# The last query/key/value tile of a post-norm layer reordered to key, value, query, and the fold's work moved between engines

## The chip, the cores and the metric

The kernel runs on all 8 cores of one Trainium2 chip; each core computes two of the 16 sequences by itself. The metric is device time in microseconds (us) of the slowest core; lower is better.

## The reference

x has the shape 16 x 1024 x 512, float32. For each sequence:

```
q, k, v = split(x @ Wqkv.T + bqkv)              # 512 each, 16 heads of 32
q, k = rope(rmsnorm(q) * gq), rope(rmsnorm(k) * gk)
qf, kf = relu(q), relu(k)
vk = sum over tokens of [v, 1] (x) kf           # per head: 33 x 32
attn = (qf @ vk.T)[:32] / ((qf @ vk.T)[32] + 1e-6)
x = layernorm(x + rmsnorm(attn @ Wout.T + bout) * gout)
x_prev = x shifted by one token
r = sigmoid((mu_r * x + (1 - mu_r) * x_prev) @ W_r.T)
k = (mu_k * x + (1 - mu_k) * x_prev) @ W_k.T
x = layernorm(x + r * (relu(k)**2 @ W_v.T))
```

The attention is linear: nothing of a sequence can be attended to before the sum `vk` over all of its 1024 tokens is there.

## The kernel before

**Tiles and slots.** A core has 2048 tokens in 16 tiles of 128, eight per sequence (TB = 8, LAST = 15). The program of each engine is written out slot by slot, s = 0 to 32, with counting semaphores between engines; nothing is scheduled at run time, and each engine works strictly in its own order. In slots 0 to 15 tile s gets its key, query and value products (`k_product`, `q_product`, `v_product`, 12 matmuls each: float32 is split into a high and a low part, and three of the four partial products are taken). The bias is written into the PSUM bank ahead of a product. Squares are summed by ScalarE (`k_squares`, `q_squares`), the gain and the rotary parts come from VectorE (`k_gain`, `k_parts`), the rotation's sum and the RMS power from GpSimd (`k_rotate`, `q_rotate`, `qk_rms`; the last waits for both sums), the features from ScalarE (`k_features`). `kv_product(s)` adds tile s into `vk` in `psum_kv`.

**The fold.** When a sequence's eight tiles are in, `take_kv` copies the blocks of `vk` out, `fold_transposes` transposes them, `sums_diag` makes four diagonal matrices of the sums of the features, `sums_broadcast` spreads these over the partitions by a matmul, and `fold_product` multiplies `vk` into the output weights (four products, one per bank, by plain float32 matmuls). `fold_high` and `fold_low` split the result. Sequence 0 folds around slots 8 and 9, sequence 1 in slot 16.

**Attention, lag of 9.** Tile n = s - 9 is attended to in slot s: `q_denominator`, `q_scale`, `q_transposes`, `q_high`/`q_low`, `o_bias`, `o_product`. One slot later `o_norm`, the residual and the first layer norm follow (`o_squares`, `o_rms`, `residual`, `h_stats`, `inverse_std`, `y_write`). In slot n + 12 `y_transpose` and `y_leave` write y to DRAM in blocks of 32 x 32 (four DMAs a tile), and `y_return` reads it back transposed (four DMAs a tile, eight a block).

**Mixing, slots 16 to 32.** Blocks b of two tiles. GpSimd takes differences of neighbouring tokens (`token_before`, `difference`), VectorE mixes (`mixed(b, 0..3)` for the key, `4..7` for the receptance), ScalarE and VectorE/GpSimd split high and low (`mixed_high`, `mixed_low`), then `key_product`, `receptance_product`, `key_act`, `key_low`, `value_product`, `gate_of`, `gated`, and the second layer norm. The attention of tiles 7 to 15 goes on beside it. The weights of receptance and value are cast on chip (`mix_w_high`, `receptance_low`, `mix_w_low`). In slot 16 VectorE's order is `o_norm(6)`, `q_low(7)`, `y_transpose(4)`, `sums_diag(1)`, `mixed`, and so on to `fold_low(1)` and `q_scale(8)`.

**SyncE** issues every DMA in one order: in slot 15 the rest of x for tile 6, the four receptance weights, `y_leave(3)`, and the eight returns of block 0; in slot 16 the value weights, `y_leave(4)` and the returns of block 1.

**Memory.** The query/key/value stage and the mixing stage use the same area of SBUF, cut twice; `yT`, the mixes and the gates lie over the inputs, biases and rotary parts.

TensorE's order around the last tile of a sequence, and at the start of the mixing stage:

```
for s in range(2, MIX_START): k_product(s); [s == 9: fold_product(0)]; q_product(s);
    q_transposes(n); kv_product(s - 1); v_product(s); o_product(n);
    [s == 8: fold_transposes(0); sums_broadcast(0)]
slot 16: q_transposes(7); kv_product(15); o_product(7); fold_transposes(1); sums_broadcast(1);
    fold_product(1); key_product(0, 0..1); receptance_product(0)
```

## Time and profile before

| | |
|---|---|
| median of 3 runs | 381.05 us (379.68 to 381.15) |
| the profiled execution | 380.62 us |
| its span, slowest core (0) | 378.8 us |
| spans of the other cores | 375.5 to 377.7 us |
| TensorE busy | 350.5 us (93%) |
| VectorE busy | 275.3 us (73%) |
| GpSimd busy | 210.1 us (55%) |
| ScalarE busy | 203.8 us (54%) |

A row of the trace names an instruction by its line, engine (PE is TensorE, DVE is VectorE, ACT is ScalarE, POOL is GpSimd, SPq is SyncE's DMA queue), operation and tiles. L388, L390 and L391 are the three matmuls of `product`, whatever it computes; `area` is any tile of the shared area. L907 is `sums_diag`, L955 `o_norm`, L991 VectorE's `mixed_low`, L983 `mixed`, L886 the second rotary part, L865 `x_low`, L445 `sums_broadcast`, L460 `fold_product`, L601 the squares, L676 `take_kv`, L597 `mix_w_high`, L718 the last instruction of `key_act`, L1219 `difference`, L317 `y_return`, L355 the receptance weights.

### The profile page before, as it was taken

To read this page: it belongs to the slowest core of one execution; us is meant where nothing else is said; L and a number is where in the kernel's file an instruction comes from. 1 tells how busy PE (TensorE), PEld (TensorE's weight loads), DVE (VectorE), ACT (ScalarE), POOL (GpSimd) and SP (SyncE) were. 2 spreads that over 40 slices of the span, in tenths; PEclk is the share of its full clock that TensorE was granted. 3 is DMA by queue.
4 is the path that set the end of the run, shared out by engine and by line. 5 is a ranking of instruction groups with operands and counts; after the bars stand their busy time and mean duration, and the time that the engine had idled before them with its cause. 6 is when DMAs were issued, how large, how long until landed. Compare 5 with 4: busy or idle time off the path is not lost. (4 is left out here: it accounts for less than half of the span.)

```text
span 378.8 us, 6403 instructions; the slowest of 8 cores (375.5 to 378.8 us)
## 1 busy us (share of the span) xinstructions
PE 350.5 (93%) x2159; PEld 285.5 (75%) x2159; DVE 275.3 (73%) x458; ACT 203.8 (54%) x399; POOL 210.1 (55%) x308
## 2 busy tenths in 40 slices
PE   5988999999999999999799999899899897999993
PEld 3866788887688888888557897786777786988973
DVE  2485666645779788987499987987897849684834
ACT  4755665456666566654667174183363473545351
POOL 1035555443336557655937287487477587647353
PEclk9998999999999999999899999999999999999997
DMA  7986111111101231145350052242331424232011
GB/s 203 323 250 169 29 29 29 30 28 55 57 1 57 58 83 29 50 144 114 116 110 0 26 112 69 68 104 73 67 99 57 84 86 93 74 85 57 30 55 55
DMA packets 54945, 30.83 MB, mean 81 GB/s; under 512 B 35584, under 2 KB 44416, under 8 KB 54912
## 3 DMA queue, kind: packets, MB, share of 16 engines
q1 hardware_dynamic: 54912, 30.42, 30.3%
q8 instruction: 17, 0.28, 0.3%
q14 instruction: 16, 0.13, 0.1%
HBM read 22.02 MB, written 8.39 MB: 80 GB/s over the span
## 5 line engine op out<-in xcount | busy, mean ns | idle before, releaser
L1151 POOL TENSOR_TENSOR area<-area 128x256 f32<-128x256 f32 x32 | 23.0, 740 | 57.0 <-DVE area L886 56.9
L1191 POOL TENSOR_SCALAR var_eps<-mean_var 128x1 f32<-128x1 f32 x32 | 10.0, 312 | 64.1 <-DVE mean_var L962 61.7
L388 PE MATMUL psum_q<-wa_hi,key_hi 128*128 128x256 f32 x128 | 37.6, 294 | 6.6 <-DVE wa_lo L991 6.6
L707 ACT ACTIVATE wa_hi<-area 128x512 fp32r<-128x512 f32 x32 | 19.6, 627 | 37.3 <-DVE area L983 37.3
L390 PE MATMUL psum_q<-wa_lo,key_hi 128*128 128x256 f32 x128 | 36.9, 289 | 0.0
L388 PE MATMUL psum_v<-wa_hi,area_r 128*128 128x512 f32 (+1 forms) x92 | 36.9, 401 | 0.0
L391 PE MATMUL psum_q<-wa_hi,key_lo 128*128 128x256 f32 x128 | 36.9, 288 | 0.0
L983 DVE SCALAR_TENSOR_TENSOR area<-area,mu 128x256 f32<-128x256 f32 x64 | 33.3, 576 | 3.7 <-POOL area L1219 3.7
L390 PE MATMUL psum_v<-wa_lo,area_r 128*128 128x512 f32 (+1 forms) x92 | 35.5, 386 | 0.0
L391 PE MATMUL psum_v<-wa_hi,area_r 128*128 128x512 f32 (+1 forms) x92 | 35.4, 385 | 0.0
L388 PE MATMUL psum_k<-wa_hi,area_r 128*128 128x512 f32 x64 | 27.5, 429 | 5.8 <-DVE wa_lo L856 3.2
L727 ACT ACTIVATE y<-h_sum,shift,inv_std 128x512 f32<-128x512 f32 x16 | 13.1, 818 | 36.3 <-POOL shift L1199 36.3
L388 PEld LDWEIGHTS psum_q<-wa_hi,key_hi 128*128 128x128 f32 x128 | 25.2, 197 | 8.0 <-issue 7.9
L1151 POOL TENSOR_TENSOR q_ring<-area 128x256 f32<-128x256 f32 x32 | 24.5, 786 | 9.5 <-DVE area L886 9.5
L388 PE MATMUL psum_o<-fold_hi,qT_hi 128*128 128x512 f32 x64 | 25.7, 402 | 2.8 <-ACT psum_o L605 2.8
L1186 POOL TENSOR_TENSOR h_sum<-h_sum,x_res 128x512 f32<-128x512 f32 x16 | 23.6, 1473 | 8.3 <-DVE h_sum L955 8.3
L1224 POOL TENSOR_TENSOR area<-area,y 128x512 f32<-128x512 f32 x15 | 22.8, 1518 | 9.3 <-DVE area L1003 9.3
L388 PE MATMUL psum_k<-wa_hi 128*128 128x512 f32 x64 | 25.5, 398 | 1.5 <-POOL wa_lo L1235 1.5
L955 DVE SCALAR_TENSOR_TENSOR h_sum<-psum_o,rms,gain_o 128x512 f32<-128x512 f32 x16 | 12.0, 751 | 20.3 <-POOL rms L1180 20.3
L391 PE MATMUL psum_k<-wa_hi,area_r 128*128 128x512 f32 x64 | 26.5, 414 | 0.0
L390 PE MATMUL psum_k<-wa_lo,area_r 128*128 128x512 f32 x64 | 26.4, 412 | 0.0
L996 DVE TENSOR_TENSOR area_r<-area,area_r 128x512 fp32r<-128x512 f32 x16 | 17.3, 1080 | 11.8 <-ACT area L718 11.8
(170 smaller groups left out, 1080.7 us busy)
## 6 DMA issues: line engine op xcount, KB each, us to landing
area<-x_T SPq DMA_DIRECT2D x16, 256.0 KB, 2.9
x_res<-x SPq DMA_DIRECT2D x16, 256.0 KB, 2.7
y_mid<-y_blocks SPq DMA_DIRECT2D x64, 64.0 KB
area<-y_mid SPq DMA_DIRECT2D x64, 64.0 KB, 2.6
out<-area SPq DMA_DIRECT2D x15, 256.0 KB, 2.0
y<-w_kqv SPq DMA_DIRECT2D x8, 256.0 KB, 6.3
y<-w_ffn SPq DMA_DIRECT2D x6, 256.0 KB, 9.9
q_ring<-w_kqv SPq DMA_DIRECT2D x4, 256.0 KB, 8.7
```

The costliest lines, as they stand in the source:

```text
L388: nc.tensor.matmul(psum, lhs_hi(c), rhs_hi(c), start=(c == 0 and not onto), stop=False, skip_group_check=onto)
L390: nc.tensor.matmul(psum, lhs_hi(c), rhs_lo(c), start=False, stop=False, skip_group_check=onto)
L391: last = nc.tensor.matmul(psum, lhs_lo(c), rhs_hi(c), start=False, stop=(c == KC - 1), skip_group_check=onto)
L707: nc.scalar.activation(hi[:, c:c + 2], mix[:, c:c + 2], ACT.Copy).then_inc(a_m, 1)
L727: nc.scalar.activation(dst, src, ACT.Identity, bias=shift[:, place, n:n + 1], scale=inv_std[:, place, n:n + 1]).then_inc(done, 1)
L955: nc.vector.scalar_tensor_tensor(out=h_sum[:, n % 2, :], in0=psum_o[:, :], scalar=rms[:, n, SO:SO + 1], in1=gain_o[:, :], op0=ALU.mult, op ...
L983: nc.vector.scalar_tensor_tensor(out=(mix_k, mix_r)[i // KC][:, c], in0=diff[:, c], scalar=mu[:, 1 - i // KC, c:c + 1], in1=yT[:, b % 2, c ...
L996: nc.vector.tensor_tensor(uT_lo[:, 2 * i:2 * i + 2], act_u[:, i], f32(uT_hi[:, 2 * i:2 * i + 2]), ALU.subtract).then_inc(d_ul, 1)
L1151: last = nc.gpsimd.tensor_tensor(parts[0][:, :, side], parts[1][:, :, side], parts[2][:, :, 1 - side], ALU.add)
L1186: nc.gpsimd.tensor_tensor(h_sum[:, n % 2, :], h_sum[:, n % 2, :], x_res[:, n % 2, :], ALU.add) \
L1191: nc.gpsimd.tensor_scalar(var_eps[:, place, n:n + 1], mean_var[:, place, n, 1:2], LN_EPS, None, ALU.add).then_inc(eps_added, 1)
L1224: nc.gpsimd.tensor_tensor(z[:, t % 2, :], z[:, t % 2, :], y[:, t % Y_RING, :], ALU.add).then_inc(p_z, 1)
```

## The change

The last tile's products come in the order key, value, query, and its kv product follows them at once, ahead of tile 6's output product; the key's RMS power no longer waits for the query's sum of squares. The fold's matmuls change places with products: those of sequence 0 all lie in slot 9, those of sequence 1 come before tile 7's output product. ScalarE makes the diagonals instead of VectorE. The return of y's block 0 is issued ahead of the receptance weights, and the value weights come right behind these, a slot sooner. The area is cut in another order, and the waits that protect it move to single mixes. VectorE's, ScalarE's and GpSimd's orders of slots 9, 15 and 16 follow.

```diff
 # area: cut order
+        k_cos, k_sin = cut([P, D]), cut([P, D])
         bias_kqv = cut([P, 3, D])
+        k_rot, k_feat = cut([P, D]), cut([P, D])
+        q_cos, q_sin = cut([P, D]), cut([P, D])
         gain_kq = cut([P, 2, D])
-        q_cos, q_sin, k_cos, k_sin, k_rot, k_feat = (cut([P, D]) for _ in range(6))
 # SyncE: y_return
                 elif b == 1:
-                    sp.wait_ge(a_pk, TILES)
-                    sp.wait_ge(a_pq, TILES)
+                    sp.wait_ge(p_kr, TILES)
...
+                if s == MIX_START - 1:
+                    for t in range(BT):
+                        y_return(t)
                 if s == TILES - 1:
                     sp.wait_ge(d_qs, REC_AFTER)
                     for c in range(KC):
                         sp.dma_start(rec_stage[c], mix_weights(0, c)).then_inc(rec_in, 16)
-                if s == MIX_START:
-                    sp.wait_ge(t_kv, TILES)
-                    sp.wait_ge(p_qr, TILES)
                     for c in range(KC):
                         sp.dma_start(val_stage[c], mix_weights(2, c)).then_inc(val_in, 16)
                 if within(s - Y_LAG, TILES) is not None:
                     y_leave(s - Y_LAG)
-                if s == MIX_START - 1:
-                    for t in range(BT):
-                        y_return(t)
 # TensorE, slots 3 to 15 (slots 3 to 8 and 10 to 14 as before)
+                elif s == TB + 1:
+                    fold_transposes(0)
+                    sums_broadcast(0)
+                    q_product(s)
+                    fold_product(0)
+                    kv_product(s - 1)
+                    q_transposes(n)
+                    v_product(s)
+                    o_product(n)
...
+                else:
+                    q_transposes(n)
+                    kv_product(s - 1)
+                    v_product(s)
+                    q_product(s)
+                    kv_product(s)
+                    o_product(n)
 # TensorE, slot 16
                     q_transposes(n)
-                    kv_product(TILES - 1)
-                    o_product(n)
                     fold_transposes(1)
                     sums_broadcast(1)
                     fold_product(1)
+                    o_product(n)
 # ScalarE
+            def sums_diag(seq):
+                act.wait_ge(a_kd, seq + 1)
+                act.wait_ge(out_in, 4 * 16)
+                need(act, t_ks, seq)
+                for c in range(KC):
+                    last = nc.scalar.activation(k_diag[:, c], ident[:, :], ACT.Copy, scale=kv_sums[:, seq, c:c + 1])
+                last.then_inc(a_dg, 1)
...
+                if s == LAST:
+                    o_bias(n)
+                    q_high(n)
+                    for c in (0, 1):
+                        mix_w_high(rec_hi, rec_stage, rec_in, a_rec, c)
+                    v_take(s)
+                    k_features(s)
+                    y_write(m)
+                    q_squares(s)
+                    take_kv(1)
+                    sums_diag(1)
+                    break
                 if s == TB + 1:
+                    take_transposes(0)
+                    take_sums(0)
+                    q_squares(s)
                     for c in range(KC):
                         fold_high(0, c)
...
                 if s == TB:
                     take_kv(0)
-                    take_transposes(0)
-                    take_sums(0)
-                if s == TILES - 1:
-                    act.wait_ge(t_k, TILES)
-                    for c in range(KC):
-                        mix_w_high(rec_hi, rec_stage, rec_in, a_rec, c)
-            v_take(TILES - 1)
-            k_features(TILES - 1)
+                    sums_diag(0)
 # ScalarE, slot 16
                     o_squares(m)
                     q_high(n)
-                    o_bias(n)
-                    take_kv(1)
                     take_transposes(1)
                     mixed_high(0, 0)
                     take_sums(1)
+                    o_bias(n)
                     mixed_high(0, 1)
+                    for c in (2, 3):
+                        mix_w_high(rec_hi, rec_stage, rec_in, a_rec, c)
+                    mixed_high(0, 2)
+                    mixed_high(0, 3)
                     o_squares(n)
                     for c in range(KC):
                         fold_high(1, c)
-                    mixed_high(0, 2)
-                    mixed_high(0, 3)
 # VectorE: mixed(b, i)
+                if b == 0 and i == 2:
+                    dve.wait_ge(a_kf, TILES)
+                elif b == 0 and i == KC:
+                    dve.wait_ge(t_kv, TILES)
+                    dve.wait_ge(p_qr, TILES)
 # VectorE, slots (in slot 9 q_denominator(0), q_scale(0) move from the start to here)
                 k_gain(s)
                 k_parts(s)
+                if s == LAST:
+                    q_scale(n + 1)
+                    h_stats(m)
+                    q_low(n)
+                    q_gain(s)
+                    q_parts(s)
+                    break
...
-                if s == TB:
-                    sums_diag(0)
 # VectorE, slot 16
-                    o_norm(m)
-                    q_low(n)
-                    y_transpose(s - Y_LAG)
-                    sums_diag(1)
                     for i in range(KC):
                         mixed(0, i)
-                    for i in range(PAIRS):
-                        mixed_low(0, i)
+                    q_low(n)
+                    o_norm(m)
+                    mixed_low(0, 0)
+                    mixed_low(0, 1)
                     for i in range(KC, 2 * KC):
                         mixed(0, i)
                     h_stats(m)
-                    fold_low(1)
+                    y_transpose(s - Y_LAG)
                     q_denominator(n + 1)
                     q_scale(n + 1)
+                    fold_low(1)
 # GpSimd: slot 15 (last_k_rms and last_q_rms are qk_rms for one column each), slot 16
+                if s == LAST:
+                    last_k_rms()
+                    k_rotate(s)
                 if m is not None:
                     inverse_std(0, m, d_mv, p_ve, p_is)
                     mean_shift(0, m, p_is, p_sh)
...
-                    receptance_low(0)
-                    q_rotate(TILES - 1)
-                    o_rms(m)
                     token_before(0)
                     difference(0, 0)
                     difference(0, 1)
+                    last_q_rms()
+                    o_rms(m)
+                    q_rotate(TILES - 1)
+                    receptance_low(0)
                     residual(m)
```

## Rows read from the trace of the kernel before

**Rows 1.** The spans of the cores: span, mean granted TensorE clock.

```profile
core 0: 378.8 us, clock 0.981
```

**Rows 2.** Waits of TensorE, whole span: us in total, times, longest.

```profile
PE psum_q L388 <- DVE wa_lo L991: 6.6, 4, 2.2
...
PE psum_o L388 <- ACT psum_o L605: 2.8, 1, 2.8
...
PE psum_k L445 <- DVE k_diag L907: 0.8, 1, 0.8
```

**Rows 3.** Stretches, core 0: length, busy time per engine, granted clock, DMA share, GB/s.

```profile
185.00:190.00 5.00, 3.27 (x9) 2.62 (x10) 4.13 (x6) 1.77 (x6) 4.86 (x7) 0.72 0.67 225
190.00:195.00 5.00, 4.17 (x15) 2.44 (x14) 4.69 (x8) 2.34 (x5) 2.35 (x2) 0.93 0.56 107
```

**Rows 4.** The same stretch on core 5.

```profile
185.00:190.00 5.00, 3.38 (x16) 2.59 (x16) 4.33 (x5) 1.58 (x5) 5.00 (x5) 1.00 0.69 214
```

**Rows 5.** Waits of TensorE on core 5, 90 to 225.

```profile
PE psum_k L445 <- DVE k_diag L907: 2.4, 1, 2.4
```

**Rows 6.** VectorE in time, 165 to 226: start, us, instruction, [idle before].

```profile
175.95 0.68 DVE L886 TENSOR_TENSOR area<-psum_k,area 128x512 f32<-128x512 f32 x1
...
187.84 4.60 DVE L907 TENSOR_SCALAR k_diag<-ident,kv_sums 128x128 f32<-128x128 f32 x4 [0.67 <-ACT kv_sums L677]
...
208.66 0.74 DVE L955 SCALAR_TENSOR_TENSOR h_sum<-psum_o,rms,gain_o 128x512 f32<-128x512 f32 x1
...
209.92 1.40 DVE L924 SCALAR_TENSOR_TENSOR q_prod<-q_ring,k_sum 128x512 f32<-128x512 f32 x1
...
216.77 1.26 DVE L991 TENSOR_TENSOR wa_lo<-area,wa_hi 128x512 fp32r<-128x512 f32 x2
```

**Rows 7.** VectorE in time, 226 to 258.

```profile
243.43 1.26 DVE L991 TENSOR_TENSOR wa_lo<-area,wa_hi 128x512 fp32r<-128x512 f32 x2
```

**Rows 8.** TensorE in time, 165 to 226.

```profile
170.97 0.39 PE L388 MATMUL psum_k<-wa_hi,area_r 128*128 128x512 f32 x1
...
173.69 0.39 PE L388 MATMUL psum_q<-wa_hi,area_r 128*128 128x512 f32 x1
...
180.18 0.39 PE L388 MATMUL psum_o<-fold_hi,qT_hi 128*128 128x512 f32 x1
...
192.58 1.10 PE L445 MATMUL psum_k<-k_diag,ones 128*128 128x512 f32 x2 [0.83 <-DVE k_diag L907]
...
197.06 0.28 PE L390 MATMUL psum_q<-wa_lo,key_hi 128*128 128x256 f32 x1
...
202.69 0.40 PE L388 MATMUL psum_k<-wa_hi 128*128 128x512 f32 x1
```

**Rows 9.** TensorE in time, 84 to 116.

```profile
94.87 1.12 PE L445 MATMUL psum_q<-k_diag,ones 128*128 128x512 f32 x2 [0.81 <-DVE area L886]
```

**Rows 10.** VectorE in time, 84 to 116.

```profile
92.75 0.88 DVE L907 TENSOR_SCALAR k_diag<-ident,kv_sums 128x128 f32<-128x128 f32 x4 [1.00 <-ACT kv_sums L677]
```

**Rows 11.** ScalarE in time, 165 to 226.

```profile
186.52 1.10 ACT L676 ACTIVATE kv_diag<-psum_kv 32x128 f32<-32x128 f32 x4
...
194.79 0.59 ACT L601 ACTIVATE squares<-psum_o 128x512 f32<-128x512 f32 x1
...
198.68 2.18 ACT L597 ACTIVATE wa_hi<-area 128x512 fp32r<-128x512 f32 x4
...
204.29 0.61 ACT L718 ACTIVATE area<-area 128x512 f32<-128x512 f32 x1
```

**Rows 12.** GpSimd in time, 165 to 226.

```profile
203.58 2.80 POOL L1219 TENSOR_TENSOR area<-area 128x512 f32<-128x512 f32 x2
```

**Rows 13.** The DMA queue of SyncE in time, 160 to 226.

```profile
171.82 5.32 SPq L317 DMA_DIRECT2D area<-y_mid  x8
```

**Rows 14.** VectorE in time, 148 to 165.

```profile
159.25 1.01 DVE L865 TENSOR_TENSOR area_r<-area,area_r 128x512 fp32r<-128x512 f32 x1
```

**Rows 15.** Landing of the receptance weights (L355).

```profile
DMA to landing us min/median/max: 3.2/3.5/5.3
```

More of the change, by code:

```diff
@@ L230, in postnorm_layer @@
         p_ms, p_rms = sem("p_ms"), sem("p_rms")
+        p_km, p_kl = sem("p_km"), sem("p_kl")
         a_kf = sem("a_kf")
[L233 to L234 removed]
+        a_kd, a_dg, t_kvT, t_ks, a_kvT, a_ks = (
+            sem(n) for n in ("a_kd", "a_dg", "t_kvT", "t_ks", "a_kvT", "a_ks"))
         t_n, a_n, d_n = sem("t_n"), sem("a_n"), sem("d_n")
@@ L664, in k_features @@
                 act.wait_ge(p_kr, s + 1)
-                act.wait_ge(p_rms, s + 1)
+                if s < LAST:
+                    act.wait_ge(p_rms, s + 1)
+                else:
+                    act.wait_ge(p_kl, 1)
                 need(act, t_kv, s)
@@ L900, in k_parts @@
                 times_cos_sin(k_cos[:, :], k_sin[:, :], psum_k[s % 2][:, :], s, d_kp)
-            def sums_diag(seq):
-                dve.wait_ge(a_kd, seq + 1)
-                dve.wait_ge(out_in, 4 * 16)
-                need(dve, t_ks, seq)
-                for c in range(KC):
-                    last = nc.vector.tensor_scalar(k_diag[:, c], ident[:, :], kv_sums[:, seq, c:c + 1], None, ALU.mult)
-                last.then_inc(d_dg, 1)
             def fold_low(seq):
```

64 lines of the change are left out of this document (39 added, 25 removed).

## The prediction

> **What bounds the kernel now.** The spans come first: core 0 is the slowest, at 378.8 us [rows 1]; its execution took 380.62 us, 0.43 us under the shown median of 381.05, and the sum starts from 380.62. The waits of TensorE come next [rows 2]. Its idle time has two kinds: single waits where a sequence is folded (2.8 us for the output bias, 0.8 us for the diagonals), and a wait that comes back in the mixing stage, 6.6 us in four times, for VectorE's xk_lo (L991). In the stretches [rows 3] VectorE is busy for 4.69 of 5 us at 190 to 195. Last, the engines in order of time [rows 6, 7]: from the diagonals at 187.84 to the mixes behind 216.77 no row of VectorE has a wait ahead of it but one of 0.3 us, and its L991 comes at 216.77 and again at 243.43, a block of 26.66 us later. TensorE needs less for a block (the L991 waits show it), so from 187.84 on a microsecond counts where it is taken from VectorE's order. Before tile 15 has ended TensorE is the bound: its products follow one another without a gap.
>
> The granted clock is not the price of the gap. Core 0 has 0.72 at 185 to 190 (behind the 2.8 us of idle time it is at 1.2 GHz for a part), core 5 has 1.00 (2.4 GHz) there [rows 3, 4]; but core 5 then waits 2.4 us for the diagonals where core 0 waits 0.8 [rows 2, 5]. What the clock takes, the wait gives back, and I count nothing for it.
>
> **Sequence 0 (tiles 8 and 9).** Transposes and sum broadcast move from behind tile 8's value product to behind tile 9's key product, one product later (2.72 us, two starts in [rows 8]). The query parts of tile 8 that they wait for end 0.81 us after they are asked for now [rows 9], so that wait goes. The diagonals leave VectorE, where they took 0.88 us [rows 10]. The fold product follows the query product and has 2.7 us more for its inputs. Late next is the first output product: the last of fold_low's four subtractions ends some 1.3 us after the fold's last product, and behind it stand k_bias(10), o_bias(0), q_high and q_low, about 0.6 us each: 3.7 us, while TensorE has kv, transposes and value product there, 180.18 - 173.69 - 2.72 = 3.8 [rows 8]. It holds by 0.1 us. Gain 0.8, bounds 0 and 0.9.
>
> **Last tile and fold of sequence 1.** All on the clock of the trace of before; the 0.8 is taken off at the end.
>
> TensorE, from [rows 8]: key product 170.97 to 173.7; transposes of tile 6, kv(14) and value product, 3.8, to 177.5; query, 2.7, to 180.2; kv(15), 0.4, to 180.6; output of tile 6, 2.8, to 183.4; transposes of tile 7 and of the fold, 0.55 each, to 184.5; broadcast and fold, 4.4 (192.58 to 197.0), to 188.9; output of tile 7, 2.7, to 191.6; both key products, 5.7 (197.0 to 202.69), to 197.3. The receptance product, at 202.69 now, could start 5.4 us sooner. Its inputs:
> - kv(15), needed at 180.2. k_parts(15) end at 176.6 [rows 6]; the rotation on GpSimd takes 1.4 (the pow of last_k_rms ahead of it is through by 175.8, its sum being there at 174.6), then 0.7 of ScalarE: 178.8. Cover 1.4 us. The value is taken by 178.1.
> - The broadcast, needed at 184.5. kv(15) ends at 180.6, the query's squares at 181.0; taking kv, 1.10 [rows 11] and 0.2 for the sums, to 182.3; then the diagonals on ScalarE. No row has such an instruction. Its nearest are the four copies of 32x128 in 1.10 us and four casts of 128x512 in 2.18 us [rows 11]; under zero is excluded, because this is new work for ScalarE. I take 1.1, by the short ones: 183.4. With 2.18 it is 184.5, still no wait.
> - The output of tile 7, needed at 188.9: o_norm(6) ends near 186.0, the bias at 186.9. The 2.8 us wait goes, since the fold stands before it.
> - The receptance product needs the last fold_low. VectorE: xk_lo's second half at 188.2, mix_r's four 1.7, statistics 0.8, transposition 0.6, denominator 2.7 (with q_prod at 1.40, as beside GpSimd [rows 6]), scale 1.2, fold_low 2.4: 197.6. Late by 0.3, bound 4 (the port rival below).
>
> Behind fold_low VectorE wants key_act, so ScalarE sets the rest. From the squares of tile 7's output to the end of key_act it takes 10.1 us now (194.79 to 204.90) with two casts of mix_r in it that move ahead, 1.1 by the like, and 0.2 us idle: 8.8 [rows 11]. From 191.7 that is 200.5. So key_low(0, 1) comes near 200.9 with its start, two weight halves 1.2, low part 0.6: o_norm(7) at 202.7 instead of 208.66 [rows 6], 5.9 us sooner. Beside them run GpSimd's differences of block 1, 2.80 us now [rows 12], whose returned y lands near 202 (below); one weight half can wait for them, 0.7 us. I take 5.2, so L991 comes at 211.6 instead of 216.77. TensorE's key product of block 1 then comes 5 us sooner, and its own slack (some 1.5 us of wait a block, of the 6.6) holds small lags. Bounds of this term: 2.7 (rival 1) and 7.5 (rival 4).
>
> **What is moved on SP's queue.** At tile 15 the eight returns of y (5.32 us of issuing [rows 13]) now stand ahead of the receptance weights, and eight weight loads stand together. They can start at 163.5, since xT_lo(15) ended at 160.3 [rows 14]: returns to 168.8, receptance weights to 170.5, value weights to 172.2. After their issue the receptance weights landed in 3.2 to 5.3 us [rows 15]: 175.8 at the latest. ScalarE casts the first two from 175.6, in front of v_take at 177.6: cover 0.7 us there, and 1.4 more before kv(15) is late. y_leave(3) is issued at 172.2, 3 us later, and nobody waits for it before y_return(3). y_transpose(4) moves behind the statistics, so y_leave(4) comes near 191.5, and the returns of block 1, queued behind it, land near 202. The differences of block 1 start at 203.58 now [rows 12]; in the new time GpSimd could take them from 198, but the mixes need them only near 207. Cover 3 us. On GpSimd, last_k_rms is one more pair of small instructions (0.9 us) in idle time; q_rotate(15), receptance_low and residual(6) lose rank, and the last weight part ends near 193.3, 4 us before the receptance product.
>
> **Memory.** The new cut of the area lets yT's second half wait for the rotated key only, and moves the waits for k_feat, kv and the rotated query to single mixes; by the times above (178.8, 180.6, and 186.4 for the query) none is late for mix_r at 188.2. Nothing.
>
> **Sum.** 380.62 - 0.8 - 5.2 = 374.6 us.
>
> **Rivals.**
> 1. *The port takes part of it.* VectorE instructions with both inputs in SBUF last longer beside GpSimd: q_prod 1.40 us, and the diagonals 4.60 [rows 6] instead of 0.88 [rows 10]. After the change mix_r's four, q_prod and scale lie beside residual and three weight parts. If each mix waits 0.9 as well, and one more does, fold_low ends near 202; key_low and the weight halves follow, and o_norm(7) is at 206: 2.7 us gained, 380.62 - 0.8 - 2.7 = 377.1. For it: GpSimd has 6.5 us in a row there. Against it: ScalarE holds VectorE until 199 to 200.5 anyway, so the first 1.3 us cost nothing, and no row shows a mix that waited.
> The Trainium skill, "SBUF — State Buffer", section "Who interferes with whom", says that one of VectorE and GpSimd holds the shared ports for its whole instruction while the other stands still, also where a VectorE instruction merely has two SBUF inputs and GpSimd reads. The diagonals' 4.60 us agree; the sum by this rule, with every mix held up, is 377.1, by the rows alone 374.6.
> 2. *Slower: the weights come too late.* Place: ScalarE's cast of receptance weights in front of v_take(15), behind which kv(15), the fold and all else stand. If the loads, now queued behind the returns, move only as fast as the returns are issued, 0.5 MB in 5.32 us [rows 13], the 2.6 MB of returns, receptance and value weights take 27 us from 163.5, and where all finish together, landing is at 190; casts end at 191.1, v_take at 191.7, against 178.1: 13.6 us, less 1.4 of cover: 12.2, so 380.62 - 6.0 + 12.2 = 386.8. It decides (slower than before) from a landing at 184. For it: eight loads together. Against it: four of the same loads landed in 3.2 to 5.3 us [rows 15].
> 3. *Nothing is gained in the mixing stage.* If the 26.66 us block is held by a chain that the change doesn't move (the returned y), only the 0.8 remains: 379.8. Against it: L991 at 216.77 ends a row of VectorE work from 187.84.
> 4. *More is gained:* all 5.9, and another 1.6 from small waits that go: 380.62 - 0.8 - 7.5 = 372.3.
>
> **Chances.** Forecast 0.60, own range 373.3 to 376.2; rival 1 0.17; rival 2 0.05; rival 3 0.08; rival 4 0.10. The three runs of before lie 1.5 us apart, so 0.5% (1.9 us) is about what can be told from no change. Faster: 0.60 + 0.17 + 0.10 = 0.87; same 0.08 (rival 3); slower 0.05 (rival 2). The range goes from 372.0 to 378.6: it holds the forecast, rival 1 and most of rival 4.
>
> **What would show it.** TensorE goes from the output of tile 6 into the fold without a wait over 0.3 us, and the wait ahead of tile 9 is gone. ScalarE's four diagonals take about 1.1 us. The receptance product waits under 1 us for fold_low. VectorE's first L991 of block 1 is 5.2 + 0.8 us sooner, at 210.8, and blocks of 26.66 follow. Wrong would be: a mix of over 0.5 us beside GpSimd (rival 1), ScalarE idle before its first receptance cast (rival 2), L991 near 216 (rival 3).

## The result, and the profile after

The changed kernel takes 378.51 us (median of 11 runs, 377.97 to 379.92) against 380.33 us for the kernel before in the same comparison (11 runs, 379.35 to 381.94): a ratio of 0.9953, 95% interval 0.9932 to 0.9974. It is faster, by 0.5%, where 374.6 us and 1.6% were forecast. The time lies at the upper end of the range (372.0 to 378.6), between the 377.1 of rival 1 (the port) and the 379.8 of rival 3 (nothing gained in the mixing stage), and about as far from one as from the other.

Three distances, taken on all eight cores of each profiled execution, split the time. **K** runs from the first matmul of tile 8's key product to that of tile 15's (written k(15) from here on), and holds what happens to sequence 0. **J** runs from k(15) to VectorE's first `xk_lo` of block 1 (`xk_lo` is the low part of the key's mix; L991 before, L1022 after), and holds the junction between the two stages. **End** is the rest of the span. What comes ahead of tile 8 is start-up: tile 15's key product begins anywhere from 167.78 to 170.97 us on the eight cores of before and from 167.41 to 169.09 after, and this noise, more than the change, decides which core is slowest. Medians, with the extremes of the cores:

| us | K | J | end | span |
|---|---|---|---|---|
| before | 86.26 | 45.81 (45.79 to 46.96) | 161.94 | 376.90 (375.50 to 378.80) |
| after | 85.90 | 45.06 (44.32 to 45.48) | 161.93 | 375.65 (374.70 to 376.20) |
| gain measured | 0.36 | 0.75 | 0.0 | 1.25 |
| gain predicted | 0.8 | 5.2 | 0 | 6.0 |

The two gains make 1.1 us; the two median times lie 1.8 us apart, and the interval of the ratio, 0.0026 to 0.0068 of 380.33, is 1.0 to 2.6 us. So the question is where 4.45 us of J went.

The slowest core after is core 7. Its page, and the waits of TensorE over its whole span (us in total, times, longest), stand against [rows 1, 2]:

```profile
PE 348.0 (93%) x2159; PEld 283.1 (75%) x2159; DVE 275.2 (73%) x450; ACT 206.5 (55%) x407; POOL 212.4 (56%) x310
```

```profile
PE psum_q L388 <- DVE wa_lo L1022: 5.8, 4, 2.2
PE psum_k L388 <- DVE fold_lo L939: 4.9, 1, 4.9
```

The waits of 2.8 us for the output bias and 0.8 for the diagonals are gone, and so is the 0.8 ahead of tile 9. One new wait of 4.9 us stands in their place: the receptance product of block 0 waits for the last `fold_low`, the low part of the folded weights. On the other cores it is 4.7 to 5.0. VectorE in time on core 7 (start, us, instruction, idle before) shows what made fold_low late; k(15) begins at 168.83 there:

```profile
181.11 1.66 DVE L1014 SCALAR_TENSOR_TENSOR area<-area,mu 128x256 f32<-128x256 f32 x4
...
184.16 2.92 DVE L1022 TENSOR_TENSOR wa_lo<-area,wa_hi 128x512 fp32r<-128x512 f32 x2
187.01 5.83 DVE L1014 SCALAR_TENSOR_TENSOR area<-area,mu 128x256 f32<-128x256 f32 x4
...
196.57 1.42 DVE L969 SCALAR_TENSOR_TENSOR q_scaled<-q_ring,den 128x512 f32<-128x512 f32 x1
...
199.71 0.67 DVE L939 TENSOR_TENSOR fold_lo<-psum_k,fold_hi 128x512 fp32r<-128x512 f32 x1
...
204.19 0.74 DVE L981 SCALAR_TENSOR_TENSOR h_sum<-psum_o,rms,gain_o 128x512 f32<-128x512 f32 x1
207.41 0.69 DVE L975 TENSOR_TENSOR qT_lo<-psum_t,qT_hi 128x512 fp32r<-128x512 f32 x1 [2.48 <-ACT qT_hi L722]
...
214.31 1.26 DVE L1022 TENSOR_TENSOR wa_lo<-area,wa_hi 128x512 fp32r<-128x512 f32 x2
```

The first row is mix_k, the key's four mixes, in 1.66 us. The row at 187.01 is mix_r, the receptance's: the same instruction four times on the same shapes, and it takes 5.83. Ahead of it the pair of xk_lo takes 2.92, where the pair of block 1 in the last row takes 1.26. GpSimd in time, same core, is what differs:

```profile
184.80 1.73 POOL L1284 TENSOR_TENSOR wa_lo<-y,wa_hi 128x512 fp32r<-128x512 f32 x1
186.50 1.74 POOL L1238 TENSOR_TENSOR h_sum<-h_sum,x_res 128x512 f32<-128x512 f32 x1
188.19 1.49 POOL L1284 TENSOR_TENSOR wa_lo<-y,wa_hi 128x512 fp32r<-128x512 f32 x1
189.64 2.91 POOL L1284 TENSOR_TENSOR wa_lo<-q_ring,wa_hi 128x512 fp32r<-128x512 f32 x2
```

From 184.80 to 192.55 it runs the residual and four weight parts without a gap, and they are longer too: 1.5 to 1.7 us each, where one alone takes 1.30 (e9 and e10 below). mix_k stood beside small instructions only. So each mix of mix_r seems to have waited out about one GpSimd instruction; e1 below tests it. The Trainium skill, "SBUF — State Buffer", section "Who interferes with whom", has this as an exclusive lock on a port pair that VectorE and GpSimd share, for which a VectorE instruction with two SBUF inputs and a GpSimd instruction that reads SBUF contend. The traces agree: 1.66 against 5.83 us.

What follows the late fold_low is seen on TensorE, the first matmul of the receptance product and the first transposes behind it:

```profile
200.49 0.76 PE L388 MATMUL psum_k<-wa_hi 128*128 128x512 f32 x1 [4.92 <-DVE fold_lo L939]
...
205.74 0.63 PE L469 MATMUL psum_t<-ident,q_scaled 128*128 128x128 f32 x2
```

```profile
200.00:205.00 5.00, 4.51 (x11) 3.58 (x12) 4.75 (x8) 2.10 (x4) 0.00 (x0) 0.50 0.63 124
```

```profile
200.00:205.00 5.00, 4.46 (x14) 3.56 (x15) 4.80 (x8) 2.15 (x4) 0.19 (x1) 0.66 0.69 125
```

The two stretches are core 7 and core 0 (last three columns: granted clock, DMA share, GB/s). After 4.9 us of idling core 7 is granted 0.50, that is 1.2 GHz, for the whole stretch, and the product takes 205.74 - 200.49 = 5.25 us; before it took 2.75 on every core. Core 0 is back at 2.4 GHz sooner (0.66) and needs 4.30; its J is 44.32, the shortest, and core 7's 45.48 the longest. Most of that spread is the clock, but not all: on core 1 the product takes 4.41 and VectorE's wait behind it is 1.30, yet J is 45.19, because its q_prod then runs beside GpSimd's differences and takes 1.72 us instead of core 7's 0.83. The price of the slow product is passed on: q_low(8) needs the transposes behind it, and VectorE, free at 204.93, waits 2.48 us for them (row 207.41).

Over all cores the receptance product thus starts 31.67 us after k(15), where it started 31.72 us after it before: TensorE's whole advance, 5 us, went into the wait. VectorE's o_norm(7) is 2.33 us sooner (37.69 to 35.36); from there to `xk_lo` it takes 9.68 instead of 8.12, so 1.56 of it are given back.

Behind `xk_lo` nothing differs: block 1's stands at 214.31 and block 2's at 240.96, 26.65 us later as before [rows 7], and the end is 161.93.

### The profile page after: what moved, and what is told of

Same layout as the page of the kernel before. It is cut to its first block and busy times, and to the rows that moved or that the text cites. A ratio compares the mean times of both kernels' runs of the same rounds, so it can differ in the third digit from the quotient of the medians.

```text
span 376.2 us, 6404 instructions; the slowest of 8 cores (374.7 to 376.2 us)
## 1 busy us (share of the span) xinstructions
PE 348.0 (93%) x2159; PEld 283.1 (75%) x2159; DVE 275.2 (73%) x450; ACT 206.5 (55%) x407; POOL 212.4 (56%) x310
## 5 line engine op out<-in xcount | busy, mean ns | idle before, releaser
L388 PE MATMUL psum_q<-wa_hi,key_hi 128*128 128x256 f32 x128 | 36.6, 286 | 5.8 <-DVE wa_lo L1022 5.8
L1014 DVE SCALAR_TENSOR_TENSOR area<-area,mu 128x256 f32<-128x256 f32 x64 | 37.5, 640 | 3.6 <-POOL area L1275 3.6
L391 PE MATMUL psum_v<-wa_hi,area_r 128*128 128x512 f32 (+1 forms) x92 | 35.4, 385 | 0.0
L388 PE MATMUL psum_k<-wa_hi 128*128 128x512 f32 x64 | 26.6, 415 | 7.7 <-DVE fold_lo L939 4.9
L388 PE MATMUL psum_k<-wa_hi,area_r 128*128 128x512 f32 x64 | 26.1, 407 | 5.4 <-DVE wa_lo L890 3.9
L899 DVE TENSOR_TENSOR area_r<-area,area_r 128x512 fp32r<-128x512 f32 x16 | 12.2, 764 | 19.8 <-ACT area_r L603 19.8
L388 PE MATMUL psum_q<-wa_hi,area_r 128*128 128x512 f32 x64 | 25.9, 404 | 0.3 <-DVE wa_lo L890 0.3
L1027 DVE TENSOR_TENSOR area_r<-area,area_r 128x512 fp32r<-128x512 f32 x16 | 17.2, 1077 | 11.9 <-ACT area L744 11.9
L391 PE MATMUL psum_k<-wa_hi,wa_lo 128*128 128x512 f32 x64 | 25.9, 405 | 0.0
L390 PE MATMUL psum_k<-wa_lo,wa_hi 128*128 128x512 f32 x64 | 25.9, 405 | 0.0
```

The source lines that it names most:

```text
L388: nc.tensor.matmul(psum, lhs_hi(c), rhs_hi(c), start=(c == 0 and not onto), stop=False, skip_group_check=onto)
L390: nc.tensor.matmul(psum, lhs_hi(c), rhs_lo(c), start=False, stop=False, skip_group_check=onto)
L391: last = nc.tensor.matmul(psum, lhs_lo(c), rhs_hi(c), start=False, stop=(c == KC - 1), skip_group_check=onto)
L899: nc.vector.tensor_tensor(xT_lo[:, s % 2], xT_in[:, s % 2], f32(xT_hi[:, s % 2]), ALU.subtract) \
L1014: nc.vector.scalar_tensor_tensor(out=(mix_k, mix_r)[i // KC][:, c], in0=diff[:, c], scalar=mu[:, 1 - i // KC, c:c + 1], in1=yT[:, b % 2, c ...
L1027: nc.vector.tensor_tensor(uT_lo[:, 2 * i:2 * i + 2], act_u[:, i], f32(uT_hi[:, 2 * i:2 * i + 2]), ALU.subtract).then_inc(d_ul, 1)
```

## The experiments

All are edits of the changed kernel but e4 and e10, which are edits of the kernel before. The last four columns are medians over the cores, in us: from k(15) to the start of the receptance product, from k(15) to VectorE's o_norm(7), from there to `xk_lo` of block 1, and the sum J of these two (of medians, so it may be off by 0.1).

| run | edit | time, us | ratio to before, 95% | product | o_norm(7) | rest | J |
|---|---|---|---|---|---|---|---|
| before | | 380.33 | | 31.72 | 37.69 | 8.12 | 45.81 |
| after | | 378.51 | 0.9953 (0.9932 to 0.9974) | 31.67 | 35.36 | 9.68 | 45.06 |
| e1 | weight parts held until mix_r is done | 378.09 | 0.9926 (0.9901 to 0.9952) | 28.67 | 35.24 | 8.11 | 43.35 |
| e2 | fold_low ahead of denominator and scale | 378.56 | 0.9934 (0.9911 to 0.9958) | 28.36 | 35.38 | 8.34 | 43.72 |
| e3 | both | 376.17 | 0.9893 (0.9855 to 0.9931) | 28.02 | 34.76 | 8.11 | 42.87 |
| e4 | sequence 0's part alone | 379.71 | 0.9984 (0.9962 to 1.0006) | 31.72 | 37.68 | 8.12 | 45.80 |
| e5 | e3, differences of block 1 held as well | 375.09 | 0.9860 (0.9831 to 0.9890) | 28.02 | 33.05 | 8.45 | 41.51 |
| e6 | e9 and y's transposition sooner | 377.44 | 0.9915 (0.9892 to 0.9939) | 29.69 | 34.87 | 8.46 | 43.33 |
| e7 | diagonals back on VectorE | 379.01 | 0.9957 (0.9935 to 0.9978) | 31.78 | 35.49 | 9.49 | 44.98 |
| e8 | weights ahead of y's return | 378.38 | 0.9954 (0.9931 to 0.9978) | 31.66 | 35.35 | 9.64 | 45.00 |
| e9 | e5, first weight part sooner | 374.24 | 0.9842 (0.9820 to 0.9863) | 26.86 | 32.04 | 8.45 | 40.50 |
| e10 | before, GpSimd held beside diagonals and mixes | 382.30 | 1.0064 (1.0042 to 1.0086) | 33.35 | 40.07 | 8.11 | 48.17 |

Times of e1 to e4, e5 to e8, and e9 with e10 stand beside a before of 380.75, 380.21 and 380.19 us. Start-up moves single cores by more than most of these effects (in e1's profiled execution core 5 begins k(15) at 172.17, the middle core at 168.46), so the ratios are coarse and J is the finer measure. All rows below are of core 1 unless said.

### e1, e2, e3: is it the port, or VectorE's order?

e1 (GpSimd, slot 16):

```diff
-                    receptance_low(0)
                     residual(m)
-                    for c in range(1, KC):
+                    pool.wait_ge(d_m, 2 * KC)
+                    for c in range(KC):
                         receptance_low(c)
```

> The changed kernel, with GpSimd's residual(6) ahead of the receptance weights' low parts in slot 16 and all four of these held until the last mix of block 0 is done. Port theory (the four mixes of the receptance last 5.83 us instead of 1.67 because GpSimd holds a shared port, and this is what makes fold_low late): the four mixes take under 2.2 us together, TensorE's wait for fold_low in front of the receptance product falls from 4.9 to under 1.5 us, TensorE is granted its full clock in that product, and the kernel is 3 to 5 us faster than the changed one (about 374 us). Order theory (fold_low is late because the denominator and scale of tile 8 stand ahead of it, and GpSimd's work only moves): under 1 us. A rival on the other side: the low weights, held back, become what the receptance product waits for, and the wait keeps its 4 to 5 us under another name.

e2 (VectorE, slot 16):

```diff
+                    fold_low(1)
                     q_denominator(n + 1)
                     q_scale(n + 1)
-                    fold_low(1)
```

> The changed kernel, with VectorE's fold_low(1) ahead of denominator and scale of tile 8. Order theory: the wait for fold_low falls from 4.9 to about 1.4 us, the granted clock in the receptance product stays full, and 3 us are gained (about 375.5 us), although the four mixes still last 5.8 us. Port theory alone: fold_low comes some 3.5 us sooner here too, but key_low, weight halves and o_norm(7) follow it no sooner than now, since denominator and scale stand ahead of them; gained is only what VectorE later waits for TensorE (the 2.48 us at q_low(8)), and at most 1 us more.

e3 is both edits.

> Both edits together. If port and order are two causes of one wait, the wait for fold_low is gone with the first, and the second adds under 1 us: 373 to 374 us. If they are separate, both gains add up: 371 to 372 us. The bound by TensorE's own order is about 370.5 us.

mix_r in e1 and then in e2 (VectorE in time):

```profile
186.63 1.66 DVE L1014 SCALAR_TENSOR_TENSOR area<-area,mu 128x256 f32<-128x256 f32 x4
...
193.19 0.68 DVE L939 TENSOR_TENSOR fold_lo<-psum_k,fold_hi 128x512 fp32r<-128x512 f32 x1
```

```profile
186.91 5.82 DVE L1014 SCALAR_TENSOR_TENSOR area<-area,mu 128x256 f32<-128x256 f32 x4
```

GpSimd's weight parts and ScalarE's y_write in e1 (each a row of that engine in time):

```profile
191.43 3.00 POOL L1284 TENSOR_TENSOR wa_lo<-q_ring,wa_hi 128x512 fp32r<-128x512 f32 x2
```

```profile
195.79 0.81 ACT L753 ACTIVATE y<-h_sum,shift,inv_std 128x512 f32<-128x512 f32 x1 [1.58 <-POOL shift L1251]
```

Only GpSimd's order and timing were changed in e1, and mix_r falls from 5.83 to 1.66: that GpSimd's work beside it made it long is shown. That what they share is a port is the rule cited above; what the runs add is that fold_low, which reads one input from PSUM, keeps its 0.68 us (the second row of e1) beside the weight parts that run from 191.43 to 194.43. The section of the Trainium skill named above excepts instructions with at most one SBUF input, and this row agrees. In e2 mix_r is as slow as after. TensorE's waits at the receptance product, in e1, e2 and e3:

```profile
PE psum_k L388 <- POOL wa_lo L1291: 1.9, 1, 1.9
```

```profile
PE psum_k L388 <- DVE fold_lo L939: 1.6, 1, 1.6
```

```profile
PE psum_k L388 <- POOL wa_lo L1291: 1.1, 1, 1.1
```

With either edit 4.9 us become 1.6 to 1.9, the product starts 3 us sooner, and J falls by 1.7 (e1) and 1.3 (e2). The table says where: o_norm(7) stays at 35.2 to 35.4 in both, and nearly all of the gain is in the rest, 9.68 to 8.11 and 8.34, VectorE's wait for q_low(8) being gone. It is not the clock alone that is won back: on cores 1, 5 and 6 of e1 the product still takes 4.3 to 4.4 us, and the rest is 8.1 there too. Here a slow product cost something only where it also started late.

Why is o_norm(7) no sooner in e1? fold_low is done there 27.2 us after k(15) (31.55 on core 7 after), but now GpSimd itself is late. Held for 2.2 us, it makes its low part (L1291), behind the weight parts in its order, what TensorE waits for; ScalarE waits 1.58 us for GpSimd's shift (the row above), and key_act stands behind that; and GpSimd's differences of block 1 run at 200.10, as soon as y has landed, beside VectorE's low part and weight halves. So the 3 to 5 us that were expected of e1 did not come, nor the 3 us of e2's order theory: e2 gained only what VectorE had waited for at q_low(8), as its port branch says. Together the edits give 2.2, not 3.0, less than either branch of e3's expectation. What is left in e3 is that collision:

```profile
199.09 1.28 DVE L895 TENSOR_TENSOR wa_lo<-area,wa_hi 128x512 fp32r<-128x512 f32 x2
...
200.89 2.97 DVE L895 TENSOR_TENSOR wa_lo<-area,wa_hi 128x512 fp32r<-128x512 f32 x2
```

These are the two pairs of value weight halves (L895): 1.28, and 2.97, that is 1.7 more, beside GpSimd's differences of block 1. The prediction had allowed 0.7 us for such a wait. In the changed kernel itself the differences come too late to meet the halves.

### e5: the differences held too

e3, and on GpSimd:

```diff
                     if b + 1 < BLOCKS:
                         token_before(b + 1)
+                        if b == 0:
+                            pool.wait_ge(d_val, KC)
                         difference(b + 1, 0)
```

> Both edits of the third run, and GpSimd's two differences of block 1 held until VectorE's four low parts of the value weights are done. Measure: J, from the first matmul of the last key product to VectorE's first xk_lo of block 1, 45.8 us in the kernel before, 45.1 changed, 42.9 in the third run. Port theory: the second pair of weight halves, 2.97 us beside the differences, takes 1.3, VectorE's o_norm(7) comes 1.7 us sooner and J falls to about 41.2. Rival: the differences are late for the mixes of block 1 then, or VectorE waits for the residual behind them, and J stays near 42.9.

```profile
201.57 1.28 DVE L895 TENSOR_TENSOR wa_lo<-area,wa_hi 128x512 fp32r<-128x512 f32 x2
```

The pair is down to 1.28, o_norm(7) comes 1.7 us sooner, and J falls by another 1.36, to 41.51. TensorE still waits 1.3 us for GpSimd's low part.

### e9: the first weight part into GpSimd's idle time

e5, but with the hold of the weight parts cut differently:

```diff
                     difference(0, 1)
+                    receptance_low(0)
                     last_q_rms()
 ...
                     residual(m)
                     pool.wait_ge(d_m, 2 * KC)
-                    for c in range(KC):
+                    for c in range(1, KC):
```

> The fifth run with one more edit, the first low part of the receptance weights ahead of the query's RMS power (GpSimd is idle there for 1.6 us); y's transposition stays in slot 16, unlike in the sixth run, where VectorE waited 4.5 us in front of it for the store of the tile before. GpSimd's chain to the receptance product gets 1.3 us shorter. If GpSimd sets that product (it waits 1.27 us for GpSimd's low part in the fifth run), J falls from 41.5 to about 40.5 (the value that the prediction gave), and the time to about 374 us. If the moved part holds up q_rotate(15) or the first mixes, J stays at 41.5 or grows.

```profile
185.26 2.92 DVE L1022 TENSOR_TENSOR wa_lo<-area,wa_hi 128x512 fp32r<-128x512 f32 x2
188.11 1.66 DVE L1014 SCALAR_TENSOR_TENSOR area<-area,mu 128x256 f32<-128x256 f32 x4
...
200.71 1.28 DVE L895 TENSOR_TENSOR wa_lo<-area,wa_hi 128x512 fp32r<-128x512 f32 x2
201.91 0.74 DVE L981 SCALAR_TENSOR_TENSOR h_sum<-psum_o,rms,gain_o 128x512 f32<-128x512 f32 x1
...
210.36 1.26 DVE L1022 TENSOR_TENSOR wa_lo<-area,wa_hi 128x512 fp32r<-128x512 f32 x2
```

```profile
189.85 1.30 POOL L1284 TENSOR_TENSOR wa_lo<-y,wa_hi 128x512 fp32r<-128x512 f32 x1 [2.22 <-DVE area L1014]
191.11 2.56 POOL L1284 TENSOR_TENSOR wa_lo<-q_ring,wa_hi 128x512 fp32r<-128x512 f32 x2
```

GpSimd waits 2.22 us for mix_r, but now has one weight part less behind it, and TensorE has no wait over 0.6 us from 165 to 225 on any core; the receptance product takes 2.83 us and the granted clock is 1.00 from 190 to 205 on all eight. J is 40.50, 4.56 less than after, and o_norm(7) (row 201.91) leads `xk_lo` (210.36) by 8.45 us, with no wait between. Its J is the one that was forecast (40.6), but the orders are not: fold_low is done 1.9 us sooner than the prediction had it, because e2's edit is in it, and o_norm(7) 0.3 later, so that the agreement is in part a coincidence. It beats both kernels: 374.24 us, 374.24 / 378.51 = 0.989 of the changed kernel. The xk_lo pair is still 2.92, beside the residual.

### e6: y's transposition sooner

e9's edits, and VectorE's `y_transpose(4)` taken out of slot 16 and put between q_low and q_gain of the last tile, so that block 1's y returns earlier.

```diff
                     h_stats(m)
                     q_low(n)
+                    y_transpose(s + 1 - Y_LAG)
                     q_gain(s)
                     q_parts(s)
 ...
                     h_stats(m)
-                    y_transpose(s - Y_LAG)
```

> The edits of the fifth run, the first low part of the receptance weights moved ahead of the query's RMS power (where GpSimd is idle), and VectorE's transposition of y's tile 4 moved from slot 16 into VectorE's idle time before q_gain(15), so that y's block 1 is on its way some 10 us sooner. GpSimd's chain to the receptance product is 1.3 us shorter: TensorE's wait for its low part, 1.1 us, goes. J about 40.5 us, the time 373 us, 2.3 us under the third run's middle core. Rival: q_gain or the fold's matmuls are delayed by the moved work, J 42 or more.

```profile
180.32 0.71 DVE L998 STREAM_TRANSPOSE y_blocks<-y 128x512 f32<-128x512 f32 x1 [4.50 <-DMA y_mid<-y_blocks]
```

On core 5 VectorE stands still for 4.50 us: the buffer of the transposed y is free only when y_leave(3) has read it, and that store stands behind the returns and eight weight loads on SyncE's queue. q_gain, the query and the mixes are late behind it, and J is 43.33, 2.8 more than in e9; only one core, whose store was early, has 40.52. So the edit's price is a wait of its own: with the loads in their new order, y_transpose(4) has to stand about where the change put it.

### e7 and e8: the other parts of the change

e7 makes the diagonals on VectorE again (`tensor_scalar`, behind q_parts of the last tile, and in slot 8), all else as in the changed kernel:

```diff
-                    sums_diag(1)          # ScalarE, behind take_kv(1)
+                    sums_diag(1)          # VectorE, behind q_parts(15)
```

> The changed kernel with the diagonals of both sequences back on VectorE (behind the query parts of tile 15, where GpSimd is idle). If the move to ScalarE was worth the 4.60 us that they took, the kernel is as slow as before or slower, J over 48. If their place mattered and not the engine, they take 0.9 us here, J is 0.9 to 1 us longer than the changed kernel's 45.1, and the time is unclear from it.

```profile
182.39 0.86 DVE L931 TENSOR_SCALAR k_diag<-ident,kv_sums 128x128 f32<-128x128 f32 x4
...
188.41 5.83 DVE L1012 SCALAR_TENSOR_TENSOR area<-area,mu 128x256 f32<-128x256 f32 x4
```

0.86 us instead of 4.60 [rows 6], since nothing large runs on GpSimd at that place, and J stays (44.98 against 45.06). That is not only because the long wait hides it: mix_r is done 24.1 us after k(15), where it was 24.0 after. The gain at the diagonals came from where they stand, not from ScalarE. mix_r, which now stands beside GpSimd's long instructions as the diagonals did, takes 5.83 in e7 too.

e8 gives SyncE's queue its old order back: the receptance weights first, then y_leave(3), the returns of y behind it, and the value weights a slot later:

```diff
-                if s == MIX_START - 1:
-                    for t in range(BT):
-                        y_return(t)
                 if s == TILES - 1:
 ...
+                if s == MIX_START:
                     for c in range(KC):
                         sp.dma_start(val_stage[c], mix_weights(2, c)).then_inc(val_in, 16)
                 if within(s - Y_LAG, TILES) is not None:
                     y_leave(s - Y_LAG)
+                if s == MIX_START - 1:
+                    for t in range(BT):
+                        y_return(t)
```

> The changed kernel with SyncE's old order: receptance weights ahead of y's return of block 0 in slot 15, value weights in slot 16. The differences of block 0 then wait for y until about 180, 2 us later than the 177.9 of the changed kernel, and the first mixes with them. If that is on the path J grows by 1 to 2 us. If the 4.9 us wait of the receptance product hides it, J stays at 45.1. ScalarE's receptance casts stand 2 us sooner and gain nothing.

J is 45.00: the order of the loads is worth nothing here. On core 1 GpSimd waits 0.34 us for the returned y of block 0 in e8, and not at all after; ScalarE waits for the weights after, and not in e8. Neither reaches TensorE.

### e4: sequence 0 alone

The kernel before with the changed order of slots 8 and 9 only:

```diff
-                if s == TB + 1:
-                    fold_product(0)
-                q_product(s)
+                if s == TB + 1:
+                    fold_transposes(0)
+                    sums_broadcast(0)
+                    q_product(s)
+                    fold_product(0)
 ...
```

> The kernel before, with the order of slot 9 changed alone (transposes, broadcast and fold of sequence 0 placed behind the key and the query product; ScalarE and VectorE follow); the diagonals stay on VectorE. By the prediction's first term 0.8 us are gained: 379.5 us where before is 380.3, tile 9's wait for the query parts of tile 8 gone, the fold of sequence 1 as in the kernel before. If TensorE's slack is eaten later in the mixing stage, 0.

From tile 8's key product to tile 15's it takes 83.30 to 169.15, 85.85 us, on core 0, as in the changed kernel (85.90): the whole 0.4 us of K is this part's. The time, 0.9984 with an interval that reaches over 1, can't tell it from nothing. Its diagonals stayed on VectorE, 0.88 us, and the gain is the same. Half of the 0.8 is lost two products later. The first rows are TensorE's at the start of tile 0's output product, the first one of the kernel (changed kernel, core 7), then VectorE's low part that it needs:

```profile
105.48 0.39 PE L391 MATMUL psum_v<-wa_hi,area_r 128*128 128x512 f32 x1
106.01 0.50 PE L388 MATMUL psum_o<-fold_hi,qT_hi 128*128 128x512 f32 x1
```

```profile
105.27 0.69 DVE L975 TENSOR_TENSOR qT_lo<-psum_t,qT_hi 128x512 fp32r<-128x512 f32 x1 [1.15 <-ACT qT_hi L722]
```

The value product's last matmul starts at 105.48, the next one at 106.01 instead of 0.23 later: 0.3 us, because q_low ends only at 105.96, behind 1.15 us of waiting for ScalarE's query high.

### e10: the port freed in the kernel before

```diff
                     difference(0, 1)
+                    pool.wait_ge(d_m, 2 * KC)
                     residual(m)
```

> The kernel BEFORE the change with one edit: in slot 16 GpSimd waits until the eight mixes of block 0 are done before it goes on with residual(6) and the receptance weights' low parts 1 to 3. Port theory: VectorE's four diagonals, 4.60 us there, take 0.9, J falls from 45.8 by 2 to 3 us, and the time from about 380.5 to about 378, as far as the whole change of eight hundred lines' order brought it. Rival: the diagonals' 4.60 us are the instruction's own (four in a row), or GpSimd's later weights become what the receptance product waits for, and J stays within 0.5 of 45.8.

```profile
186.05 0.88 DVE L907 TENSOR_SCALAR k_diag<-ident,kv_sums 128x128 f32<-128x128 f32 x4 [0.67 <-ACT kv_sums L677]
...
191.20 1.67 DVE L983 SCALAR_TENSOR_TENSOR area<-area,mu 128x256 f32<-128x256 f32 x4
...
204.84 2.97 DVE L861 TENSOR_TENSOR wa_lo<-area,wa_hi 128x512 fp32r<-128x512 f32 x2
```

```profile
192.94 1.30 POOL L1186 TENSOR_TENSOR h_sum<-h_sum,x_res 128x512 f32<-128x512 f32 x1 [7.33 <-DVE area L983]
```

```profile
PE psum_k L388 <- POOL wa_lo L1235: 2.4, 1, 2.4
```

The diagonals fall from 4.60 to 0.88 with nothing changed but GpSimd's hold, so GpSimd's work beside them made them long. They read one 128x128 tile and a column of scalars, not two tiles. The kernel still gets 0.6% slower, J 48.17 against 45.81, and the expected gain of 2 to 3 us fell. It was lost in two ways, which the cores tell apart. On cores 1, 3 and 6 J is 46.65, 0.85 more than before: GpSimd now idles 7.33 us in a row, its residual and weight parts come late, TensorE waits 2.4 us for its low part, ScalarE waits 3.09 us for its shift with key_act behind it, and VectorE 0.84 us for key_act. The differences lengthen the second pair of weight halves (2.97) instead of the first. On the other five J is 48.1 to 48.2, and those 1.6 us more are the clock's. TensorE in e10 on core 0, then on core 1, behind the 2.8 us wait for the output bias (last three columns: granted clock, DMA share, GB/s):

```profile
185.00:190.00 5.00, 4.91 (x17) 3.98 (x18) 2.98 (x9) 1.11 (x5) 0.76 (x1) 0.66 0.67 197
```

```profile
185.00:190.00 5.00, 5.00 (x20) 3.35 (x21) 3.27 (x10) 2.55 (x8) 0.62 (x1) 1.00 0.66 196
```

Tile 7's output product takes 4.41 us on core 0 and 2.85 on core 1. Before, it was slow on six of eight cores, and the wait for the diagonals was shorter there by as much (0.8 us on core 0, 2.4 on core 5), as the prediction says. With the diagonals quick that wait is gone, and the slow product costs its full 1.6 us.

## Why the prediction missed

**The step that failed** is "mix_r's four 1.7", in the line of VectorE's work from xk_lo to fold_low. On core 7, counted from k(15), and on core 1 of e9 (k(15) at 169.89) where the port is free:

| us after k(15) | predicted | after | e9 |
|---|---|---|---|
| xk_lo done | 17.2 | 18.2 | 18.3 |
| mix_r done | 18.9 | 24.0 | 19.9 |
| fold_low done | 26.6 | 31.6 | 24.7 |
| o_norm(7) | 31.7 | 35.4 | 32.0 |
| `xk_lo` of block 1 | 40.6 | 45.5 | 40.5 |

mix_r took 5.83, 4.1 more, and xk_lo was done 1.0 later than the sum had; statistics to fold_low took 7.5, about as was assumed (7.7). fold_low is then 5.0 us late. In e1, with GpSimd's weight parts held, mix_r takes 1.66 and fold_low is done at 27.2: this step accounts for all but 0.6 us of fold_low's delay. TensorE was ready at 26.7 and waited 4.9; the sum had said 0.3 and named 4 as the bound. Behind it 1.3 us did cost nothing, as the argument against rival 1 had it, and o_norm(7) is 3.7 late, not 5.0. ScalarE's chain was late as well, for it waited for the mixes (below).

**What the sum didn't have** is the product behind the wait: 2.5 us longer on core 7, and with it VectorE's 2.48 us for q_low(8). Against that, o_norm to `xk_lo` otherwise took 10.12 - 2.48 = 7.6 instead of 8.9. Together 3.7 + 2.5 - 1.3 = 4.9, which is core 7's 45.5 - 40.6. "What the clock takes, the wait gives back" was read from the 2.8 us wait of before, where the wait for the diagonals followed; here no wait behind it gave it back, and e10 shows the same of the kernel before once the diagonals are quick.

**Rival 1 was right in its mechanism and too small.** It had every mix held up, for 0.9 us; they were held up for 1.04 each, and fold_low ended at 31.55 against its 31.0. Its o_norm(7) at 206, 35.0, was nearly met (35.4). Its 377.1 lacks the wait for q_low. Against it stood that no row showed a mix that waited. That holds for the rows that the prediction read, up to 258 us, but not for the trace of before. Seven of its 64 mixes, in blocks 5 to 7 and on every core, took 1.2 to 1.5 us. VectorE and then GpSimd in the trace of before, core 0:

```profile
314.41 3.47 DVE L983 SCALAR_TENSOR_TENSOR area<-area,mu 128x256 f32<-128x256 f32 x4
```

```profile
313.33 2.04 POOL L1219 TENSOR_TENSOR area<-area 128x512 f32<-128x512 f32 x2
315.33 1.47 POOL L1186 TENSOR_TENSOR h_sum<-h_sum,x_res 128x512 f32<-128x512 f32 x1
```

So a row was there that prices a mix beside GpSimd. In the stretch that was read stand the diagonals' 4.60 [rows 6], and a pair of weight halves beside GpSimd's differences [rows 12] that took 2.98 us where the next pair took 1.28:

```profile
203.95 2.98 DVE L861 TENSOR_TENSOR wa_lo<-area,wa_hi 128x512 fp32r<-128x512 f32 x2
```

In block 0 of before, the diagonals stood beside GpSimd's residual and weight parts; the change put mix_r in their place and left GpSimd's row of work where it was. Rival 1's chance should have been the larger, and the sum should have begun from it.

**What held.** TensorE runs without a wait over 0.3 us from the key product of tile 15 to the end of both key products. ScalarE's four diagonals, for which no row existed, took 1.28 us (1.1 taken, 2.18 the bound), and the receptance weights, some 2 us later than forecast, held up nothing that TensorE waits for (ScalarE in time, core 7):

```profile
175.30 1.15 ACT L612 ACTIVATE wa_hi<-y 128x512 fp32r<-128x512 f32 x2 [1.85 <-DMA q_ring<-w_ffn]
...
180.35 1.28 ACT L702 ACTIVATE k_diag<-ident,kv_sums 128x128 f32<-128x128 f32 x4
...
190.00 0.63 ACT L733 ACTIVATE wa_hi<-area 128x512 fp32r<-128x512 f32 x1 [3.53 <-DVE area L1014]
192.87 0.63 ACT L733 ACTIVATE wa_hi<-area 128x512 fp32r<-128x512 f32 x1 [2.24 <-DVE area L1014]
```

ScalarE idled 1.85 us ahead of its receptance casts, which by the prediction's own list would point to rival 2. But nothing that TensorE needed was late by it: v_take(15) began at 176.36, and kv(15) followed the query product at once. The last two rows are casts of mix_r that wait 3.53 and 2.24 us for mixes held at the port, with o_squares(7) and fold_high behind them: the mixes' delay goes through ScalarE too, and in e2, where only VectorE's order is changed, o_norm(7) stays at 35.4.

**Sequence 0** gave 0.36 and not 0.8: the diagonals and the wait ahead of tile 9 went as said, and the "holds by 0.1 us" at the first output product did not hold, by 0.3. The remaining 0.1 wasn't traced.

**In sum:** 6.0 predicted, 1.1 measured by K and J; of the 4.9 us missing, 4.45 are the junction and 0.44 sequence 0. Step by step e3, e5 and e9 win back 2.2, 3.55 and 4.56 us. These steps are more than the port undone: fold_low's new place and the sooner weight part are changes of order that the forecast didn't have, and e1, the hold alone, wins only 1.7, because it makes GpSimd late in its turn. By the table, 35.36 - 32.04 = 3.3 us of e9's gain lie ahead of o_norm(7), and 9.68 - 8.45 = 1.2 behind it, where VectorE had waited for the late and slow product.

## What to carry to other kernels

When VectorE's order is changed, lay each of its instructions that reads two SBUF tiles (or, as the diagonals, one and a column of scalars) beside what GpSimd runs at its new time, and price it at one GpSimd instruction more. A long row at the old place (here the diagonals) may belong to the place, and what is moved there inherits it. Before arguing that an instruction never waited, look for it in the whole trace, not only in the stretch that is being changed. If a wait of several microseconds on TensorE is left in a sum, price the next product at 1.2 GHz, and ask who waits for that. Holding GpSimd back pays only where its own work has slack: a hold gained 1.7 us of J in the changed kernel, and together with three changes of order and timing 4.6, while a longer one lost 0.85 us in the kernel before, and 2.4 on the cores where it also took away the wait that had hidden a slow clock.

## What the runs showed of the hardware

Both sides can get longer: beside the mixes GpSimd's 128x512 instructions take 1.5 to 1.7 us instead of 1.30, and a 128x256 mix 1.46 on average (5.83 / 4) instead of 0.42 (1.66 / 4). Beside the four diagonals of before, GpSimd's took 1.3 and were not longer; the diagonals alone paid.

How often the granted clock falls behind a wait of the receptance product differs over the runs. After 4.7 to 5.0 us all eight cores show 0.50 to 0.67 in the stretch 200 to 205 (after). After 2.4 to 2.5 us seven of eight show 0.66 to 0.87 (e10). After 1.7 to 1.9 us three of eight show less than 1.00 (e1, 195 to 205), and after 1.1 to 1.6 us none (e2, e3, e5). Taking the wait away (e9) leaves all at 1.00. The length of the wait alone doesn't decide it: behind the same 2.8 us wait for the output bias, tile 7's output product was slow (4.4 us and more) on six of eight cores before, and on five of eight in e10 (4.1 and more), and took 2.8 on the others.
